# Self-attention values of the first two tiles multiplied as whole f32 operands, with 20 filler tasks instead of 30

### What is the reference?

```python
qkv = jnp.einsum('bsd,ed->bse', x, w_qkv) + b_qkv      # 16 heads of 16
scores = jnp.einsum('bhqd,bhkd->bhqk', q, k) / math.sqrt(Hd)
attn = jax.nn.softmax(scores + causal[None, None], axis=-1)
out = jnp.einsum('bhqk,bhkd->bhqd', attn, v)
x = _layernorm(x + (out.reshape(B, S, D) @ w_out.T + b_out))
x = _layernorm(x + cross_attention(x, ctx))            # 16 heads of 128, 4 key heads, rmsnorm on q and k
x = _layernorm(x + two_experts_by_argmax(x))           # gelu expert or relu expert, 256 -> 512 -> 256
```

### What was edited?

For tiles 0 and 1 the values and the turned exponentials stay whole f32, and a unit's product is one f32 matmul for each pair of blocks (4) instead of three f16 ones (12). VectorE's part of `turn_read` is gone for those 8 units, and its low part of the values for those 2 tiles. The whole values of both tiles lie in the room that holds cross-attention's queries later. 30 fills become 20, and PLAN gets new times. The queries and keys of tile 1 are still split. `s_av_hi`, the bank releases and the waits are renumbered to match.

```diff
+WHOLE_V = (0, 1)
-FILLS = range(30)
+FILLS = range(20)
...
+    if name == "turn" and k < NA and k // 4 in WHOLE_V:
+        return ("act",)
...
-        queries = sb("queries", [128, PAIR, 2, 1024], f16)
+        query_room = sb("query_room", [128, 2 * 2 * 2 * 8 * VW], f16)
+        queries = query_room[:, 0:PAIR * 2048].rearrange("p (u l n) -> p u l n", u=PAIR, l=2)
+        v_whole = query_room[:, :].bitcast(f32).rearrange("p (t j k n) -> p t j k n", t=2, j=2, k=8)
...
+        def whole(k):
+            return k < NA and k // 4 in WHOLE_V
+        def whole_pairs(k):
+            return probsT[:, PLACE[k] % PAIR, :, :].rearrange("p l n -> p (l n)").bitcast(f32)
...
# ScalarE, a_read and turn_read
+                    if k in WHOLE_V:
+                        act.wait_ge(s_whole_ones, k + 1)
+                        for x in range(2):
+                            done = act.activation(v_half(v_whole[:, k], x), bank[half[x]], ACT.Copy)
+                        done.then_inc(freed["act"], 1)
...
+                    if whole(k):
+                        act.activation(whole_pairs(k), bank_of(job)[:, :], ACT.Copy).then_inc(freed["act"], 1)
...
# VectorE
-                    read_low_values(k)
+                    if k not in WHOLE_V:
+                        read_low_values(k)
...
-                elif name == "turn_read":
+                elif name == "turn_read" and not whole(k):
...
# TensorE, a_values
-                            for c, (low_v, low_p) in enumerate(SPLITS):
+                            if whole(k):
+                                done = pe.matmul(bank_of(job)[:, pair * VW:(pair + 1) * VW],
+                                                 whole_pairs(k)[:, pair * 128:(pair + 1) * 128],
+                                                 v_whole[:, t, j, 4 * i + r, :], start=True, stop=True)
+                            for c, (low_v, low_p) in enumerate(() if whole(k) else SPLITS):
...
# PLAN: the fills
-        ("fill", FILLS, (0.627, 22.505, 23.389, 23.830, 26.106, 36.669, 37.109, 37.993, 41.140, 44.143, 44.583,
-            45.023, 45.464, 46.348, 46.788, 47.229, 47.669, 48.109, 48.550, 49.434, 50.318, 51.557, 51.997, 67.204,
-            70.727, 71.167, 71.608, 76.150, 76.590, 79.079)),
+        ("fill", FILLS, (0.627, 22.949, 23.389, 43.396, 43.836, 44.277, 45.588, 46.028, 46.468, 46.909, 47.349,
+            48.233, 49.235, 50.119, 51.487, 71.959, 72.844, 76.942, 77.382, 77.823)),
```

More of the change, by code:

```diff
@@ L69 @@
     (("ctx", 0), 2.220, 7.058, "dve", 7.818),
-    (("wk", 0), 2.700, 8.999, "dve", 10.105),
+    (("wk", 0), 2.700, 8.999, "dve", 12.313),
     (("wv", 0), 4.620, 14.107, "pool", 15.257),
     (("aout", 0), 6.540, 15.074, "pool", 18.628),
[L73 to L90, removed]
+    (("ctx", 1), 7.500, 22.266, "dve", 23.372),
+    (("x", 1), 19.719, 23.838, "pool", 26.005),
+    (("xo", 0), 24.098, 28.254, "dve", 29.360),
+    (("xq", 0), 27.096, 31.900, "pool", 33.049),
+    (("x", 2), 30.620, 40.015, "pool", 40.736),
+    (("xq", 1), 35.475, 40.549, "dve", 43.433),
+    (("xo", 1), 41.827, 45.672, "dve", 48.170),
+    (("xq", 2), 44.694, 48.640, "pool", 52.964),
+    (("x", 3), 49.430, 54.191, "pool", 55.318),
+    (("ctx", 2), 55.389, 58.799, "dve", 59.476),
+    (("xq", 3), 56.409, 60.400, "pool", 62.332),
+    (("xo", 2), 60.202, 64.726, "dve", 66.184),
+    (("xo", 3), 64.758, 73.599, "dve", 106.278),
+    (("ctx", 3), 67.445, 145.079, "dve", 149.081),
+    (("down", 0), 107.539, 158.045, "dve", 172.857),
+    (("down", 1), 149.807, 159.012, "pool", 160.457),
+    (("up", 0), 174.117, 186.927, "pool", 188.076),
+    (("up", 1), 174.597, 187.893, "dve", 190.339),
 )
@@ new lines @@
+        ("a_scores", A_PAIRS, (12.931, 14.797, 38.998, 44.717, 67.297, 78.707, 109.932, 119.150)),
+        ("turn", SOFT, (22.061, 22.505, 23.830, 30.767, 47.789, 48.791, 53.300, 53.760, 72.400, 78.263, 80.286,
+            88.207, 89.005, 94.169, 106.589, 114.532, 120.425, 122.560, 126.734, 133.734, 138.229, 141.572,
+            145.229, 156.379, 167.464, 179.765, 190.734, 206.611, 219.994, 225.583, 233.060, 242.026)),
+        ("a_values", A_UNITS, (26.110, 27.055, 31.211, 32.583, 50.559, 52.372, 57.103, 58.031, 76.588, 88.651,
+            93.056, 93.815, 137.077, 137.875, 142.016, 144.875)),
@@ new lines @@
+        ("o_turn", TILES, (38.102, 63.549, 117.876, 149.402)),
+        ("a_out", TILES, (41.705, 70.268, 120.869, 154.688)),
+        ("k_project", CHUNKS, (16.493, 20.669, 27.983, 39.869, 68.876, 104.045, 167.908, 170.574)),
+        ("v_project", CHUNKS, (17.885, 19.277, 24.274, 29.375, 131.898, 143.483, 183.938, 185.330)),
+        ("k_turn", CHUNKS, (25.666, 32.139, 41.261, 49.675, 105.437, 137.431, 175.978, 192.628)),
+        ("norm_turn", TURNED, (51.928, 84.459, 133.290, 169.300, 176.422, 207.055, 237.853, 259.246)),
@@ new lines @@
+        ("x_query", X_UNITS, (54.204, 64.398, 73.284, 81.560, 90.157, 100.741, 111.633, 127.886, 138.673, 146.503,
+            160.957, 171.966, 180.209, 195.351, 200.813, 212.341)),
+        ("x_squares", X_UNITS, (63.993, 76.183, 84.903, 93.410, 103.640, 120.020, 130.785, 142.370, 149.846,
+            160.552, 175.573, 187.430, 200.408, 207.499, 216.690, 228.926)),
+        ("x_scores", X_UNITS, (68.168, 79.578, 89.449, 99.203, 105.881, 127.178, 131.190, 142.775, 153.980,
+            163.856, 174.865, 186.722, 198.250, 210.803, 221.888, 223.426)),
@@ new lines @@
+        ("x_values", X_UNITS, (80.730, 99.911, 110.803, 118.320, 125.904, 145.673, 153.150, 159.722, 169.744,
+            183.108, 194.521, 211.511, 222.596, 229.331, 238.297, 245.370)),
+        ("x_out", X_UNITS, (85.308, 107.033, 114.976, 123.004, 134.178, 150.251, 156.823, 164.564, 176.866,
+            187.835, 203.712, 217.095, 226.027, 233.504, 242.470, 249.099)),
+        ("f_up", UPS, (191.178, 193.072, 198.958, 215.240, 220.438, 224.134, 236.404, 246.200, 247.649, 254.897,
+            256.347, 257.796, 262.589, 264.039, 265.488, 269.837)),
@@ L171 @@
[L171 to L175, removed]
+        ("a_read", TILES, (10.653, 35.398, 61.367, 96.500)),
+        ("soft_exp", SOFT, (20.036, 21.075, 22.799, 26.361, 44.099, 48.091, 51.598, 53.060, 71.022, 74.566, 79.395,
+            86.902, 87.768, 90.419, 100.380, 106.444, 114.754, 117.268, 121.623, 125.187, 134.518, 135.557,
+            139.361, 152.454, 161.920, 176.561, 183.329, 201.725, 209.483, 216.937, 227.612, 238.986)),
@@ new lines @@
+        ("k_read", CHUNKS, (18.818, 27.036, 33.940, 42.881, 71.891, 108.158, 170.233, 177.348)),
+        ("v_read", CHUNKS, (20.585, 23.348, 25.870, 32.866, 133.494, 146.361, 188.860, 189.351)),
+        ("turn_read", SOFT, (24.372, 24.862, 29.221, 31.409, 49.606, 51.108, 54.725, 55.215, 73.108, 78.905,
+            82.875, 89.874, 90.968, 94.811, 107.576, 115.302, 121.133, 123.202, 127.516, 137.630, 138.871, 143.802,
+            145.871, 157.021, 168.106, 180.706, 191.376, 207.895, 220.636, 226.225, 233.702, 242.668)),
@@ new lines @@
+        ("k_turn_read", CHUNKS, (29.711, 33.357, 41.903, 53.609, 106.993, 138.120, 179.056, 193.270)),
+        ("a_split", TILES, (39.278, 65.692, 118.518, 150.044)),
+        ("norm_turn", TURNED, (52.570, 88.317, 135.067, 172.622, 178.566, 208.919, 238.495, 260.179)),
+        ("q_parts", PAIRS, (55.849, 57.324, 66.430, 68.602, 75.114, 76.589, 83.951, 85.427, 91.802, 93.277,
+            102.634, 104.109, 113.278, 115.793, 129.531, 132.017, 140.318, 141.793, 148.148, 150.782, 162.602,
+            165.088, 173.611, 175.086, 181.854, 185.306, 196.996, 199.239, 204.207, 206.420, 213.986, 215.462)),
@@ new lines @@
+        ("sq_parts", PAIRS, (59.333, 59.866, 68.068, 70.240, 79.944, 82.342, 88.807, 89.341, 95.301, 100.928,
+            105.584, 109.376, 120.599, 123.693, 133.985, 136.106, 143.268, 144.292, 153.003, 157.512, 166.564,
+            167.097, 179.639, 180.173, 189.841, 193.852, 202.274, 202.808, 208.385, 210.032, 218.223, 222.851)),
+        ("x_values_read", PAIRS, (81.756, 83.366, 101.462, 102.048, 111.829, 112.415, 119.346, 119.932, 126.930,
+            128.006, 146.852, 147.437, 154.176, 154.762, 160.748, 161.334, 171.451, 172.036, 184.134, 184.720,
+            195.547, 196.133, 212.537, 213.123, 223.622, 224.208, 230.357, 230.943, 239.534, 240.120, 246.396,
+            246.982)),
@@ L176 @@
+        ("f_up", UPS, (194.386, 198.472, 205.682, 217.485, 222.083, 228.161, 240.706, 247.845, 249.294, 256.542,
+            258.423, 259.442, 264.234, 266.013, 267.525, 271.482)),
+        ("norm_end", NORMED, (50.097, 80.547, 131.006, 164.078, 168.596, 200.714, 234.193, 257.412, 265.002,
+            268.263, 274.693)),
+        ("gate", TILES, (190.375, 235.204, 243.159, 261.046)),
     ),
     "dve": (
-        ("constants", ONCE, (21.345,)),
-        ("a_read", TILES, (11.617, 35.505, 62.154, 97.135)),
@@ new lines @@
+        ("soft_m", SOFT, (16.292, 18.703, 20.737, 23.993, 41.543, 45.865, 49.319, 51.179, 69.124, 72.579, 75.080,
```

(117 more changed lines are left out.)

146 lines of the change are left out of this document (28 added, 118 removed).

### What does the profiler show before the change?

One profiled execution on the slowest core, in us unless ns is written; L12 is line 12 of the kernel. 1 busy time (PEld: TensorE's weight loads), 2 busy tenths in 40 slices (PEclk: granted clock), 3 DMA queues, 4 the chain that ended last, 5 costly groups with the idle time before them and its releaser, 6 DMA issues.

```text
span 284.9 us, 8207 instructions
## 1 busy us (share of the span) xinstructions
PE 274.7 (96%) x3100; PEld 251.4 (88%) x3100; DVE 229.5 (81%) x484; ACT 212.7 (75%) x476; POOL 217.4 (76%) x232
## 2 busy tenths in 40 slices
PE   3999999999999999999999999999999999999993
PEld 2987976799789989999989998989999998999992
DVE  3579999779998999998989678778579847885764
ACT  4658967899888895888797789897997873455531
POOL 5177758857999689779969999989989878516644
PEclk9999999999999999999999999999999999999998
DMA  6705363153000002000005001300000000000022
GB/s 215 243 17 170 120 191 107 42 182 110 3 5 2 0 2 76 2 3 3 0 19 133 0 3 30 122 2 0 2 2 1 3 2 0 2 0 2 0 71 81
DMA packets 13103, 14.05 MB, mean 49 GB/s; under 512 B 2180, under 2 KB 10760, under 8 KB 13064
## 3 DMA queue, kind: packets, MB, share of 16 engines
q1 hardware_dynamic: 13056, 13.52, 15.5%
q10 hardware_dynamic: 8, 0.00, 0.0%
HBM read 12.47 MB, written 1.05 MB: 47 GB/s over the span
## 4 chain that ended last, share of the span: by engine, by line
PE 73%; POOL 14%; issue 4%; ACT 3%; DVE 3%; DMA 2%; SPq 1%; POOLq 0%; DVEq 0%; ACTq 0%
PE bank L1384 39%; PE bank_out L1630 15%; PE bank L1475 5%; PE bank L1614 4%; PE bank L1419 3%; POOL scores L1283 3%; PE bank L1491 2%; DMA keys<-in_ctxT 2%; POOL k_rms L1266 1%; POOL q_rms L1350 1%; POOL w_a L1253 1%; POOL sq_lo L1343 1%; PE bank L1557 1%; POOL k_raw L1271 1%; POOL scores L1278 1%
## 5 line engine op out<-in xcount | busy, mean ns | idle before, releaser
L1384 PE MATMUL bank<-acts,w_xq 128*128 128x256 f32 x384 | 49.8, 286 | 0.0
L1630 PE MATMUL bank_out<-w_xo,attn 128*128 128x256 f32 x384 | 48.8, 283 | 0.0
L1384 PEld LDWEIGHTS bank<-acts,w_xq 128*128 128x128 f32 x384 | 47.0, 191 | 1.2 <-issue 1.1
L1630 PEld LDWEIGHTS bank_out<-w_xo,attn 128*128 128x128 f32 x384 | 46.1, 188 | 0.5 <-issue 0.5
L1343 POOL TENSOR_TENSOR sq_lo<-sq,sq_hi 128x512 f16<-128x512 f32 x32 | 37.6, 1177 | 9.1 <-ACT sq_hi L890 8.9
L1283 POOL TENSOR_TENSOR scores<-scores,peak 128x512 f32<-128x512 f32 x32 | 33.8, 1056 | 5.6 <-DVE peak L1071 4.7
L880 ACT ACTIVATE queries<-bank,cols 128x256 f16<-128x256 f32 x64 | 31.2, 487 | 3.7 <-PE bank L1384 3.5
L1350 POOL TENSOR_TENSOR q_rms<-q_ms,minus_half 128x8 f32<-128x8 f32 x16 | 29.6, 1852 | 4.2 <-DVE q_ms L1169 4.0
L882 ACT ACTIVATE sq<-bank,cols 128x256 f32<-128x256 f32 x64 | 31.6, 494 | 0.0
L1159 DVE SCALAR_TENSOR_TENSOR queries<-bank,cols,queries 128x256 f16<-128x256 f32 x64 | 27.4, 474 | 2.7 <-ACT sq L882 2.3
L900 ACT ACTIVATE attn<-bank,value_bias 128x512 fp32r<-128x512 f32 x32 | 20.4, 684 | 10.6 <-PE bank L1614 9.6
(11 more groups left out here) (165 smaller groups left out, 660.3 us busy)
## 6 DMA issues: line engine op xcount, KB each, us to landing
stage<-in_Wo SPq DMA_DIRECT2D x4, 512.0 KB, 3.8
stage<-in_Wq SPq DMA_DIRECT2D x4, 512.0 KB
resid<-in_x SPq DMA_DIRECT2D x4, 256.0 KB, 3.0
stage<-in_WdownT SPq DMA_DIRECT2D x2, 512.0 KB, 3.8
stage<-in_WupT SPq DMA_DIRECT2D x2, 512.0 KB, 3.9
stage<-in_ctxT SPq DMA_DIRECT2D x3, 256.0 KB, 5.4
stage<-in_xT SPq DMA_DIRECT2D x3, 256.0 KB, 3.0
out<-resid SPq DMA_DIRECT2D x3, 256.0 KB, 2.1
```

What stands on the lines that cost most here:

```text
L1384: done = pe.matmul(out_ap, still(a, c), moving(b, c), start=start and c == 0 and i == 0, stop=c == chunks - 1 and i == len(SPLITS) - 1)
L1630: done = pe.matmul(out_bank[:, j * D:(j + 1) * D], attn_x[:, a, j, h, :], w_xo_v[:, g, b, h, :], start=g == j == h == i == 0, stop=g == XK ...
```

### What were the times without the change?

| what | before |
|---|---|
| time, median of 3 (lowest to highest) | 288.58 us (286.88 to 289.51) |
| the profiled execution | 286.67 us, span 284.9 us |
| busy in the span: PE, PEld, DVE, ACT, POOL | 96%, 88%, 81%, 75%, 76% |
| granted clock of TensorE | 0.997 |
| PE busy in 20 to 80 us (fills among it) | 59.15 of 60 us |
| DVE busy in 20 to 80 us | 53.89 of 60 us |
| PE busy in 100 to 285 us | 179.93 of 185 us |
| chain of waits, shares | PE 73%, POOL 14%, issue 4%, ACT 3%, DVE 3% |

### Did it help?

About level: a run takes 0.43% more time than it did.

| what | before | after |
|---|---|---|
| time, median of 20 runs (lowest to highest) | 287.89 us (286.6 to 289.62) | 289.19 us (287.7 to 291.26) |
| ratio to before, 95% interval | | 1.0043 (1.0023 to 1.0064) |
| the profiled execution | 286.67 us, span 284.9 us | 287.70 us, span 285.8 us |
| PE busy in 20 to 80 us | 59.15 us | 58.94 us |
| DVE busy in 20 to 80 us | 53.90 us | 48.70 us |

What follows compares the result with a forecast made beforehand. TensorE was taken to set the end: 4.3 us of fills removed and 3.4 to 4.6 us of products added gave -0.9 to +0.3 us, plus about 1 us of uncovered idle; predicted 289.0 us, range 286.2 to 291.8.

Steps and rivals of the forecast that it cites:

- the price of the products: On TensorE, a unit's whole f32 product takes 0.8 to 0.95 us against 0.38 us; 8 units add 3.4 to 4.6 us.
- The rest of its list is nearly the same.: After the first 80 us TensorE's tasks hardly change, so only how much earlier it finishes those 80 us counts.
- 10 fills fewer, 4.3 us less on TensorE.: Ten filler pieces of 0.43 us each leave TensorE's list, counted as 4.3 us removed.
- About 1 us of idle that fills used to cover.: Remaining waits of POOL's shifts and powers and ScalarE's reads meet less filler, adding about 1 us of idle.
- VectorE's relief "shortens little by itself".: About 8 us leave VectorE, nearly all before 60 us; TensorE had under 1 us idle in 20 to 80 us.
- 4 subtractions gone: VectorE loses 4 subtractions of 0.69 us each, besides 8 reads of 0.68 us, about 8 us together.
- The fills' absence should not cost clock.: Fewer fills leave the granted clock full, as it stayed over gaps of some us at the start; no time added.

### Why the prediction held, and which of its steps did not

The forecast was 289.0 us, 286.2 to 291.8, most likely within 1%; measured were 289.19 us against 287.89 us before, ratio 1.0043 (1.0023 to 1.0064). The total and the range held. Part of that is luck: 289.0 us was 0.4 us above the 288.58 us that the kernel before was then taken to need, and on more runs it needs 287.89 us. The forecast rise was 0.4 us, the measured one 1.3 us. Of the steps, the price of the products was right, and the others came out at the total partly by luck.

**The main cause, which the prediction did not name.** The loss comes from the last third of the kernel, where values, fills and products are unchanged: in the profiled executions, 0.9 us apart, the first cross-attention output product starts at 86.5 us in both, and 0.8 us more pass from it to the last one. The new list of ScalarE puts one unit's exponentials between two Gelu passes: 8 table loads of 1.28 us instead of 6. At the same time TensorE's new list turns the norm of tile 2 later, at 240.6 instead of 235.7 us, and ScalarE waits 2.45 us to read it. One of the new loads stands right behind that wait and ahead of the last unit's exponentials, and TensorE, at the end of that chain over VectorE and GpSimd, sits idle 0.88 us where it had none. With only the pair of ScalarE's tasks put back, the changed kernel took 287.97 us (ratio 1.0012, 0.9981 to 1.0043), that idle time was gone, and the stretch between the two output products fell from 166.5 to 165.6 us, with 165.7 us in the kernel before; among runs of nearly full clock it took 287.30 us (4 runs) against 288.45 us (12 runs). With the new order but split values everywhere the same idle time stood there, 0.89 us, and with whole values in the old order there was none, so it comes with the order and not with the products. The same exchange in the kernel before, where nothing late stands ahead of the load, cost nothing (286.87 us, ratio 0.9979, 0.9950 to 1.0008). So it takes both, the load and the late read in front of it; the late read was not moved back by itself. With the exponentials moved ahead of the late read and all loads kept, the idle time fell to 0.39 us in the profile, which agrees, but the time over all runs, 288.77 us, can't be told from the changed kernel's. A smaller idle time of 0.27 us at 208.5 us is new as well and stayed when the pair was put back; its cause stays open. The Trainium skill, "ScalarE: Activation LUTs", section "Rules for kernel authors", says to group functions by table set and finish one set before switching; the trace agrees for the loads' number, 8 against 6, and the two exchanges show that the price of the two loads runs from nothing to about 0.9 us in the profiles (1.2 us in the medians at nearly full clock) by their place.

**"The rest of its list is nearly the same."** This is the step that failed. The diff gave every engine new times from the first to the last microsecond, and where two tasks change places, the order is another one. The prediction weighed only the first 80 us. A look for tasks of the same engine whose times cross would have shown an exponential passing a Gelu, and the groups of ScalarE in the kernel before, with 5 table loads of 1.28 us besides the first, would have shown the size of a load, though not whether it costs time.

**The price of a whole product: 0.8 to 0.95 us a unit, 0.42 to 0.57 us more.** Measured 0.84 us, 0.46 us more, 3.7 us for 8 units. Taking it from another whole product in the same trace, in ratio to its split form, was sound: that one had matrices of 32 rows and still gave the right factor of two (1.67 to 0.80 us; here 0.84 to 0.38 us).

**10 fills fewer, 4.3 us less on TensorE.** The count and the size were right, the use in the sum was wrong. Fills taken out of the kernel before moved its time to 286.93 us, ratio 0.9983 (0.9958 to 1.0008), and the first output product not at all (86.6 against 86.5 us): 3.1 us of busy time became idle. They could not pay for 3.7 us of products. That debt was real: with whole values, 20 fills and the old order the kernel took 290.16 us, ratio 1.0074 (1.0047 to 1.0100), 1.6 to 1.8 us more than the kernel before at like clock. The new order paid it, and this needs VectorE's relief, for the new order with split values started its first output product at 94.4 us. The front came out level, at 86.5 us, by a sum whose terms were others than those written.

**About 1 us of idle that fills used to cover.** Not seen: PE's busy time in 20 to 80 us is 58.94 us after and 59.15 us before. With the fills taken out and nothing else changed there were 3.1 us of such idle, and they cost no time. The microsecond that the prediction added for it in the front stood by chance for the one that was lost at the end.

**VectorE's relief "shortens little by itself".** VectorE was busy 5.2 us less in 20 to 80 us. The forecast of 4 subtractions gone was right in number, but the group of 4 that it was read from held two of tile 2, which stay, and not the two of tile 1, which go. The relief has no gain of its own in the total, as forecast, but the new order, as it stands, can't do without it: with split values it took 294.27 us, in part by its clock, a mean of 0.984 or 0.985 in all six runs. How much of the 3.7 us it pays, and how much the order, was not isolated.

**"The fills' absence should not cost clock."** It held for the fills alone: without 10 of them the runs of the kernel before had mean clocks of 0.993 to 0.999, as with them (0.983 to 1.000). It did not hold everywhere: with whole values, the old order and 20 fills TensorE was idle for 0.53 and 0.92 us ahead of 54.1 and 55.7 us, its granted clock then fell to 0.50 over 57 to 60 us, and 5 of 12 runs had a mean clock of 0.988 or 0.989. In the full change the profile shows no such fall, but 8 of its 20 runs had a mean clock of 0.988 to 0.992; of 52 runs of the kernel before 50 had 0.993 or more and two 0.983 and 0.984.

### What carries over to other kernels?

When a change comes with a new order of tasks for the whole program, read the order on its own: list the tasks of each engine that change places, all the way to the end, and on ScalarE look first for functions of two tables that become interleaved. A table load that runs while its function still waits for data cost nothing here, and one behind a late wait cost 0.9 us, so place it ahead of a wait, not behind one. Filler work that stands where the engine would wait is no credit for real work: leave it out alone and see whether the time moves.

### What did the runs show of the hardware?

- A table load is 1.28 us, and the next function starts 1.29 us after the load began (241.86, then 243.15 us). It does not wait for the data of the function that it is for: it ran at 238.66 us for exponentials whose data came at 240.4 us. The Trainium skill, "ScalarE: Activation LUTs", section "What ACT_TABLE_LOAD costs", has the 1283 ns, and a drain of about 1380 ns beside it; no such drain shows in these timelines, and the measurement decides.
- A subtraction of VectorE on 128x1024 elements, 1.22 us when GpSimd was idle, took 3.14 us (17.57 to 20.71 us) when it began 0.3 us after one of GpSimd on operands of the same size, which ended at 19.63 us. It ended 1.08 us after that, close to the 1.22 us that it takes alone, as if it had stood still until then. The Trainium skill, "SBUF — State Buffer", section "SBUF: two separate sides", tells of a port pair that whichever of the two engines starts first holds for the whole instruction; the trace agrees with that for this pair.
- Of TensorE's clock: with whole values, the old order and 20 fills the granted clock fell to 0.50 (1.2 GHz) over 57 to 60 us, behind idle stretches of 0.53 and 0.92 us, while two of 0.93 and 0.91 us, ahead of 38.66 and 53.38 us, in the kernel before with 20 fills left it at 1.00. It also fell without idle just before it: in the same run it was 0.50 over 16 to 19 us, where TensorE was busy throughout from 12.8 us, and in the new order with split values it was 0.72 in 18 to 19 us, ahead of the 1.60 us of idle that began at 19.25 us. In the profiles of the kernel before and of the full change the same work at 12 to 22 us ran at 1.00.
